# Token stage, heads and local mix of the first two chunks as plain fp32 products, and one gather for embedding row and domain number

### What is the reference?

```python
base = emb_table[token_ids]; dom = domain_map[token_ids]; out = base
for d in range(8):
    mask = (dom == d)[..., None].astype(base.dtype)
    expanded = jnp.einsum('bsd,ed->bse', base, W_exp[d])
    out = out + 0.1 * jnp.einsum('bse,de->bsd', expanded, W_proj[d]) * mask
x = layernorm(out); h = rmsnorm(x, norm1_w)
conv = causal_depthwise_conv(h, conv_w) + conv_b          # 4 taps
local = jnp.einsum('bth,oh->bto', jax.nn.silu(conv), pw_w)
q, k, v = split(jnp.einsum('bth,oh->bto', h, qkv_w), 3)   # 8 heads of 32
q, k = elu(q) + 1, elu(k) + 1
o = q * decay_scan(k * v) / sum(q * decay_scan(k))
# then: output gate, projection, mix of local and attn, residual, two feed-forward networks
```

### Which lines change?

The embedding table gets a 257th column with the domain number, so that one gather brings both; the domain numbers are then read from the gathered rows. For chunks 0 and 1 the token stage (`expand`, `correct`), the query, key and value heads, and `local_mix` become plain products of unrounded operands with the unsplit weights. The high and low parts of their operands are no longer made for these chunks; the weights are split later, before chunk 2 needs them, and the low parts wait until the plain products have read the raw weights, which lie in the same place. The normalised rows `hn` get a place that begins where the gathered rows do, with a width of 256 beside 257. The order of calls changes on ScalarE, VectorE and TensorE, in all stages.

```diff
-            v.base = at("base" + tag, base_at, [P, TT * D])
-            v.hn = v.base
+            v.rows = at("rows" + tag, base_at, [P, TT, D + 1])
+            v.row_doms = v.rows[:, :, D].bitcast(i32)
+            v.base = v.rows[:, :, 0:D]
+            v.hn = at("hn" + tag, base_at, [P, TT * D])
...
+        TOKEN_FULL, QKV_FULL, LOCAL_FULL = (0, 1), (0, 1), (0, 1)
...
-                    pool.indirect_dma_start(A[c].base[:, t * D:(t + 1) * D], None, emb,
+                    pool.indirect_dma_start(A[c].rows[:, t, :].bitcast(i32), None, emb,
...
             gather(0)
-            gather_doms(0)
             gather(1)
-            gather_doms(1)
...
             def expand(c, m):
-                pe.wait_ge(baseT_lo_ok, 2 * c + 2)
+                if c in TOKEN_FULL:
+                    pe.wait_ge(baseT_ok, 2 * c + 2)
+                    product(APS[c][m], wexp_raw, m, A[c].baseT, KD, exp_ps)
+                    return
+                pe.wait_ge(baseT_lo_ok, 2 * split_before(c, TOKEN_FULL))
                 split_product(APS[c][m], wexp_hi, wexp_lo, m * P, A[c].baseT_hi, A[c].baseT_lo).then_inc(exp_ps, 1)

             def correct(c, i):
-                pe.wait_ge(masked_lo_ok, 2 * c + 2)
-                parts = ((A[c].masked_hi, wproj_lo), (A[c].masked_lo, wproj_hi), (A[c].masked_hi, wproj_hi))
+                if c in TOKEN_FULL:
+                    pe.wait_ge(masked_ok, 2 * c + 2)
+                    parts = ((A[c].masked, wproj_raw),)
...
+            def heads(ps, c, m, done):
+                if c in QKV_FULL:
+                    pe.wait_ge(hnT_ok, 2 * c + 2)
+                    product(ps, wqkv_raw, m, A[c].x, KD, done)
...
             def local_mix(c, m):
-                pe.wait_ge(sconv_lo_ok, 2 * c + 2)
                 pe.wait_ge(vv_ok, 2 * c + m + 1)
+                if c in LOCAL_FULL:
+                    pe.wait_ge(sconv_ok, 2 * c + 2)
+                    product(APS[c][m], wpw_raw, m, A[c].sconv, KD, local_ps)
+                    return
...
+            def qkv_low_part():
+                for used in (k_ps, v_ps, q_ps):
+                    dve.wait_ge(used, 2 * len(QKV_FULL))
+                low_part(wqkv_lo, wqkv_raw, wqkv_hi, qkv_hi_ok, qkv_lo_ok)
...
@@ VectorE, the start of the list
-            low_part(wexp_lo, wexp_raw, wexp_hi, exp_hi_ok, exp_lo_ok)
-            token_lo(0, 0)
-            token_lo(0, 1)
             doms(0)
-            low_part(wproj_lo, wproj_raw, wproj_hi, proj_hi_ok, proj_lo_ok)
+            doms(1)
             mask(0, 0)
             mask(0, 1)
-            masked_split(0, 0)
-            masked_split(0, 1)
```

More of the change, by code:

```diff
@@ L350, in as32, with split_before @@
             return x.bitcast(fp32)
+        def split_before(c, in_full):
+            return len([i for i in range(c + 1) if i not in in_full])
         def up_bank(j):
@@ L718, in _ @@
             quantised(0, 0)
-            gelu_left(0, 0)
             segment_number(0, 1)
             quantised(0, 1)
+            values_in(2, 1)
+            gelu_left(0, 0)
             gelu_right(0, 0)
-            gelu_left(0, 1)
-            gelu_right(0, 1)
             segment_number(0, 2)
+            z_square(1, 0)
             quantised(0, 2)
             widen(2)
+            gelu_left(0, 1)
+            local_out(2, 0)
+            gelu_right(0, 1)
             segment_number(0, 3)
+            local_out(2, 1)
+            gate_tanh(2, 0)
             quantised(0, 3)
-            local_out(2, 0)
-            local_out(2, 1)
             gelu_left(0, 2)
+            gate_tanh(2, 1)
             gelu_right(0, 2)
[L734 to L738, removed]
             gelu_left(0, 3)
             gelu_right(0, 3)
-            z_square(1, 0)
+            segment_number(0, 4)
+            quantised(0, 4)
+            attn_out(2, 0)
             attn_out(2, 1)
-            z_square(1, 1)
             gelu_left(0, 4)
             gelu_right(0, 4)
+            z_square(1, 1)
+            quantised(0, 5)
+            quantised(0, 6)
             segment_number(0, 5)
+            gelu_left(0, 5)
+            gelu_right(0, 5)
             mix_tanh(2, 0)
             segment_number(0, 6)
[L749 to L752, removed]
+            gelu_left(0, 6)
+            gelu_right(0, 6)
+            mix_tanh(2, 1)
             quantised(0, 7)
-            mix_tanh(2, 1)
             segment_number(0, 7)
-            gelu_left(0, 6)
+            gelu_left(0, 7)
             z_mean(1)
-            gelu_right(0, 6)
             token_in(3, 0)
             token_in(3, 1)
-            gelu_left(0, 7)
             gelu_right(0, 7)
-            domain_rows(3)
             z_split(1, 0)
             z_split(1, 1)
+            domain_rows(3)
+            up_silu(1, 0)
             masked_split(3, 0)
             masked_split(3, 1)
-            up_silu(1, 0)
+            act3_split(1, 0)
             up_silu(1, 1)
+            act3_split(1, 1)
             up_silu(1, 2)
-            act3_split(1, 0)
-            act3_split(1, 1)
             act3_split(1, 2)
@@ L797, in _ @@
             queries_exp(3, 1)
+            segment_number(1, 0)
             quantised(1, 0)
-            segment_number(1, 0)
             segment_number(1, 1)
+            quantised(1, 1)
             gelu_left(1, 0)
             gelu_right(1, 0)
-            quantised(1, 1)
             quantised(1, 2)
-            segment_number(1, 2)
             gelu_left(1, 1)
             gelu_right(1, 1)
+            segment_number(1, 2)
+            segment_number(1, 3)
+            quantised(1, 3)
             gelu_left(1, 2)
-            segment_number(1, 3)
+            local_out(3, 0)
             gelu_right(1, 2)
-            quantised(1, 3)
+            segment_number(1, 4)
+            local_out(3, 1)
+            gelu_left(1, 3)
+            gelu_right(1, 3)
+            quantised(1, 4)
             widen(3)
-            segment_number(1, 4)
-            quantised(1, 4)
+            gelu_left(1, 4)
+            quantised(1, 5)
+            segment_number(1, 5)
+            gelu_right(1, 4)
             z_square(2, 0)
             z_square(2, 1)
[L817 to L823, removed]
+            segment_number(1, 6)
             quantised(1, 6)
-            segment_number(1, 5)
-            segment_number(1, 6)
             gelu_left(1, 5)
+            gelu_right(1, 5)
             gate_tanh(3, 0)
+            gelu_left(1, 6)
             gate_tanh(3, 1)
+            gelu_right(1, 6)
+            segment_number(1, 7)
+            quantised(1, 7)
             z_mean(2)
-            gelu_right(1, 5)
-            gelu_left(1, 6)
-            gelu_right(1, 6)
-            quantised(1, 7)
-            segment_number(1, 7)
+            attn_out(3, 0)
+            attn_out(3, 1)
             gelu_left(1, 7)
             gelu_right(1, 7)
-            attn_out(3, 0)
-            attn_out(3, 1)
+            mix_tanh(3, 0)
             z_split(2, 0)
-            mix_tanh(3, 0)
             z_split(2, 1)
+            up_silu(2, 0)
             mix_tanh(3, 1)
-            up_silu(2, 0)
             up_silu(2, 1)
             up_silu(2, 2)
-            z_square(3, 0)
             act3_split(2, 0)
@@ L906, in _ @@
             gelu_right(2, 6)
+            segment_number(2, 7)
+            quantised(2, 7)
             gelu_left(2, 7)
@@ L1332, in _ @@
             conv_tap(0, 1, 1)
+            conv_tap(0, 2, 0)
+            conv_tap(0, 2, 1)
+            conv_tap(0, 3, 0)
+            token_add(1, 0)
+            halo_save(0)
             token_add(1, 1)
@@ L1335, in _ @@
             token_stats(1, 1)
+            keys(0, 0)
             token_sums(1)
             token_squares(1)
[L1338 removed]
             token_variance(1)
[L1340 removed]
+            conv_silu(0, 0)
+            token_eps(1)
+            conv_tap(0, 3, 1)
+            key_value(0, 0)
             keys(0, 1)
[L1342 to L1344 removed]
+            token_norm(1, 0)
+            token_norm(1, 1)
+            conv_silu(0, 1)
+            token_y(0, 0)
             dve.wait_ge(decay_ok, 1)
             key_scans(0, 0)
[L1347 to L1348 removed]
+            key_scans(0, 1)
+            key_value(0, 1)
             queries(0, 0)
[L1350 to L1354 removed]
+            queries(0, 1)
             query_keys(0, 0)
[L1356 removed]
             query_keys(0, 1)
[L1358 to L1376 removed]
+            value_scans(0, 0)
+            value_scans(0, 1)
+            denominators(0)
+            keys(1, 0)
+            keep_kvs(0)
+            inverse_denominators(0)
+            numerators(0, 0)
+            keep_ks(0)
+            key_scans(1, 0)
+            halo_save(1)
+            conv_first(1, 0)
             numerators(0, 1)
@@ L1379, in _ @@
             normalise(0, 1)
-            keys(1, 0)
-            key_scans(1, 0)
+            keys(1, 1)
             less_value(0, 0)
-            keep_kvs(0)
-            keys(1, 1)
+            conv_first(1, 1)
+            conv_tap(1, 1, 0)
+            less_value(0, 1)
```

(167 more changed lines are left out.)

559 lines of the change are left out of this document (252 added, 307 removed).

### What does the profiler show before the change?

The page is one execution under the profiler, slowest core; times in us unless marked ns, Lnnn a source line. Parts: engine busy times, 40 slices in busy tenths (PEclk is TensorE's granted clock), DMA queues, the critical chain, the costliest instruction groups (busy, mean ns, idle before and its releaser), DMA issues.

```text
span 398.8 us, 5134 instructions
## 1 busy us (share of the span) xinstructions
PE 366.9 (92%) x1800; PEld 290.1 (73%) x1800; DVE 341.5 (86%) x643; ACT 218.3 (55%) x354; POOL 55.6 (14%) x51
## 2 busy tenths in 40 slices
PE   0667779999999999999999999999999999999994
PEld 0456567465668887765888888877588988988883
DVE  1458999999989899999998799999687557999996
ACT  3324545557452658765533559975226158959760
POOL 6721282000101017100101010001000110010000
PEclk9987979999999999999999999999999999999998
DMA  3185001003000001000000000000010000000002
GB/s 114 53 331 231 0 13 39 2 0 106 2 0 2 0 0 29 26 1 2 0 29 26 2 0 0 2 2 2 0 53 2 0 2 1 2 0 1 2 1 105
DMA packets 4905, 11.77 MB, mean 30 GB/s; under 512 B 1552, under 2 KB 1936, under 8 KB 4496
## 3 DMA queue, kind: packets, MB, share of 16 engines
q1 hardware_dynamic: 3600, 9.34, 6.2%
q0 software_dynamic: 1280, 2.11, 1.9%
HBM read 9.35 MB, written 2.10 MB: 29 GB/s over the span
## 4 chain that ended last, share of the span: by engine, by line
PE 82%; DVE 8%; POOL 4%; issue 2%; DMA 2%; ACT 2%; DVEq 0%; ACTq 0%
PE pf L1884 24%; PE pa L1884 14%; PE pf L2061 10%; PE pf L2041 5%; PE pa L1976 5%; PE pa L1877 5%; PE pa L2061 3%; PE pa L2041 2%; PE pf L1877 2%; PE pa L1890 2%; PE pf L1976 2%; POOL dom_all L400 2%; PE pa L1917 1%; DMA dom_all<-dommap,ids_sb 1%; PE pa L1949 1%
## 5 line engine op out<-in xcount | busy, mean ns | idle before, releaser
L2061 PE MATMUL pf<-wf,ring 128*128 128x256 f32 x192 | 44.5, 380 | 0.0
L2061 PEld LDWEIGHTS pf<-wf,ring 128*128 128x128 f32 x192 | 36.0, 190 | 6.8 <-issue 1.7
L411 POOL TENSOR_TENSOR msz<-msz,vecs 128x4 f32<-128x4 f32 x4 | 6.3, 1574 | 144.9 <-ACT msz L537 144.9
L554 ACT ACTIVATE sact<-pf 128x512 f32<-128x512 f32 (+1 forms) x18 | 10.7, 597 | 27.5 <-PE pf L1884 27.3
L2041 PE MATMUL pf<-w_hi,ring_r 128*128 128x256 f32 x132 | 24.5, 282 | 0.0
L2041 PE MATMUL pf<-w_lo,ring_r 128*128 128x256 f32 x72 | 20.5, 290 | 1.2 <-DVE ring_r L1199 1.2
L1884 PE MATMUL pf<-fx_hi,wup_lo 128*128 128x512 f32 x66 | 21.2, 403 | 0.0
L2041 PEld LDWEIGHTS pf<-w_hi,ring_r 128*128 128x128 f32 x132 | 20.7, 188 | 0.0
L1884 PE MATMUL pf<-fx_hi,wup_hi 128*128 128x512 f32 x66 | 20.7, 395 | 0.0
L1884 PE MATMUL pf<-fx_lo,wup_hi 128*128 128x512 f32 x66 | 20.7, 395 | 0.0
L1890 PE MATMUL pa<-idents,base 128*128 128x128 f32 x48 | 8.2, 323 | 11.7 <-DMA base<-emb,ids_sb 9.4
(11 more groups left out here) (304 smaller groups left out, 1046.3 us busy)
## 6 DMA issues: line engine op xcount, KB each, us to landing
out<-resid SPq DMA_DIRECT2D x8, 256.0 KB, 2.0
wup_lo_raw<-w_up SPq DMA_DIRECT2D x1, 1408.0 KB, 8.7
wf_lo_raw<-w_f SPq DMA_DIRECT2D x1, 1024.0 KB, 12.0
wf<-w_f SPq DMA_DIRECT2D x1, 1024.0 KB, 4.9
wqkv_lo_raw<-w_qkv SPq DMA_DIRECT2D x1, 768.0 KB, 4.3
w_lo_raw<-w SPq DMA_DIRECT2D x1, 768.0 KB, 10.1
wmix<-w_mix SPq DMA_DIRECT2D x1, 512.0 KB, 5.8
wexp_lo_raw<-w_exp SPq DMA_DIRECT2D x1, 256.0 KB, 3.1
```

The lines of the kernel that those rows point to most:

```text
L2061: mm = nc.tensor.matmul(FPS[c][t // 2][:, (t % 2) * D:(t % 2 + 1) * D], F[c].hq[:, g % 4, t * P:(t + 1) * P], wf2[:, g, :], start=(g == 0 ...
```

### What were the times without the change?

| | before |
|---|---|
| median of 3 runs | 401.81 us (400.62 to 402.12) |
| profiled execution, own time | 400.93 us |
| its span in the trace | 398.8 us |
| TensorE busy | 366.9 us (92%) |
| VectorE busy | 341.5 us (86%) |
| ScalarE busy | 218.3 us (55%) |
| GpSimd busy | 55.6 us (14%) |
| mean granted TensorE clock | 0.979 |

### What did the forecast say?

TensorE's amount of work bounds the kernel from 60 us; earlier, its waits cost time. Idle time falls 11 us, clock returns 4 to 5, products cost 8 plus 2: net gain about 5, 396.5 us, range 391 to 402 us.

### Did it help?

Change in run time: -3.3%.

| | before | after |
|---|---|---|
| median | 401.97 us (4 runs, 400.62 to 403.71) | 388.94 us (4 runs, 388.49 to 389.54) |
| ratio to before | | 0.967 (95% interval 0.963 to 0.971) |
| profiled execution, own time and span | 400.93 and 398.8 us | 389.54 and 387.7 us |
| TensorE busy | 366.9 us | 367.8 us (95%) |
| VectorE busy | 341.5 us | 330.9 us (85%) |

A forecast was written before the change was run, and what follows sets the result against it.

The forecast's parts named there:

- The forecast's own sum: Whole kernel: net gain about 5 us, written as 401.8 - 5 = 396.5 us.
- Idle time: TensorE before chunk 0's output gate: idle time, about 24 us up to 60 us, falls by about 11 us.
- TensorE's work up to the gate: Before chunk 0's output gate: changed products cost 8 us more, the clock gives back 4 to 5 us; start about 62.
- The price of one product: On TensorE: a plain product of two matmuls takes 1.81 us, six rounded ones take 1.40 us.
- The term for the clock: TensorE up to chunk 0's output gate: the clock gives back 4 to 5 us.
- the new order of the later stages moves little: Later stages: the new order of calls moves little, as TensorE has no gaps there; no size given.
- the 2 us forecast for the dearer products there: Behind chunk 0's output gate: the changed products cost TensorE 2 us more.
- The other side named: VectorE's chain for chunk 0 stays long: 6 us idle time goes, 10 us work added, about 405 us; slower 0.12.

### Why was the prediction wrong?

The forecast was 396.5 us with a range of 391 to 402 us; the measured time was 388.94 us, below the range. Direction and place were right, the size was not. Of the 7.6 us between them, 4.6 lie ahead of chunk 0's output gate (the first product with `wgate`), which started at 57.4 us where about 62 was forecast, and 1.6 behind it, where the change added 0.4 us and not 2; most of the rest is that the medians differ by 1.8 us more than the profiled executions. The forecast's own sum has a slip, as 401.8 - 5 is 396.8.

**The main cause of the measured outcome.** TensorE stands idle for 12.4 us in place of 23.8 us before chunk 0's output gate, at an unchanged 45 us of busy time (45.12 and 45.01), and the gate starts at 57.4 us in place of 68.9. Three parts bring this about together: the one gather, the plain products and the new order of calls. Every kernel that lacked one of them lost more than half of the 13.0 us gain: with the domain numbers fetched apart it took 396.5 us, with only the heads of chunks 0 and 1 split again 397.7 us, and with the old order 397.9 us. Alone, the one gather brought 5.7 us (396.4 us); leaving the sixteen low parts out of VectorE's list in the kernel before (9.4 us of its busy time) brought nothing measurable (400.9 us, ratio 0.999); extra matmuls in TensorE's waits, which lifted half of the lost clock, brought 0.3%.

**Idle time: right.** The prediction let TensorE's idle time before the output gate fall by about 11 us; it fell by 11.4. As forecast, the long wait for the domain numbers is gone (3.8 us), and chunk 1's last gather of rows is issued at 11.7 us in place of 17.1.

**TensorE's work up to the gate: the step that failed.** The prediction added 8 us for the products that become dearer there and took back 4 to 5 us for the clock, so the gate would start at about 62 us. The price of one product was right: in the trace after, a product with the raw weights takes 1.7 to 1.8 us, and 24 extra matmuls, about 5.1 us, made the changed kernel 5.2 us slower, so added work is really paid there. The Trainium skill's page "FP8 and Floating Point Precision", section "TensorE Precision Notes", says that true fp32 takes four passes through the array; the trace agrees, with 3.62 us for four plain matmuls of 512 columns (0.91 us each) against 1.40 us for six rounded ones (0.23 us each), a ratio of 3.9. The term for the clock was mis-sized. Up to the gate twenty products became dearer by 0.41 us each, 8.2 us, and yet TensorE was busy for 45.0 us where it had been 45.1: 8.3 us came back, not 4 to 5. The products' own records agree: the token products, heads and local mixes of chunks 0 and 1, of which some lie behind the gate, were busy for 43.2 us before and 44.2 us after, where 24 products times 1.40 and 1.81 us give 33.6 and 43.4 us at full rate, so that they lost 9.6 us before and 0.8 us after. In the trace of before the granted clock was 0.87, 0.79, 0.74 and 0.92 in four of the five stretches between 20 and 70 us; these shortfalls are 6.8 us, already more than the forecast took. What made up the other 1.5 us is not shown.

**Clock and idle time as separate terms of a sum.** The size was off for a deeper reason too: the prediction had no term for the order of the early calls. It followed the new order step by step, but judged only that "the new order of the later stages moves little". The order as a whole is worth 8.9 us: with all else changed and the old order kept, the kernel took 397.9 us. Ahead of the gate it is worth 6.9 us. In the old order TensorE waits 2.2 and 2.9 us for normalised rows that VectorE makes late, and the clock is 0.75 from 40 to 50 us; half of the 6.9 us is idle time (15.75 us against 12.39) and half is slower running (48.55 us busy against 45.01, with the same number of records). So here idle time and slower running came and went together. Behind the gate, by the profiled executions, the old order takes 332.4 us to the end, 2.5 us more than the kernel before (329.9), near the 2 us forecast for the dearer products there; the new order takes 330.3 us. That this stretch stayed as long as before is thus two changes that nearly cancel, of which the prediction had one; its sentence that the order of the later stages moves little missed about 2 us. Where waits are left, the clock is below 1.00 in these traces: 0.83 from 30 to 40 us behind a wait of 4.1 us, with the domain numbers fetched apart. After the change the longest wait behind the first rows is 1.1 us, and the clock is 1.00 in every stretch up to 130 us. The Trainium skill's page "TensorE: Matmul & The Clock Gate", Part 1, says that the clock is full at 2.4 GHz or halved to 1.2 GHz when the engine has been idle; the trace of before agrees, with a granted 0.50 from 28 to 30 us, right after an idle 3.8 us.

**The other side named.** As the strongest case against itself the prediction feared that VectorE's chain stays as long, only 6 us of idle time go, and the time is 405 us. VectorE was indeed full from 40 us to the gate, before and after the change. But the chain got shorter, as 12.0 us of VectorE work left it (48.4 us up to the gate before, 36.4 after) while VectorE's idle time there stayed (20.5 and 21.0 us). It has no slack after the change either: 7 extra subtractions, 4.8 us, cost 8.2 us in the changed kernel. The feared outcome did not even come in the old order (397.9 us). Its own sum, 4 us on top of 401.8, is 405.8 and not 405.

**What stays open.** Which of the three engines' new lists carries the 8.9 us was not tried, nor whether the split products could be as fast with an order made for them; the new order without the other two parts was not run either. The three losses of 7.6, 8.7 and 8.9 us were each measured with the calls in one particular place, and are not the parts' own worth in any order.

### What carries over to other kernels?

When two engines alternate on one chain, price a change by the kernel without each of its parts, not by the sum of what the parts bring alone: here each missing part cost 7.6 to 8.9 us of a gain of 13.0 us, while the one gather alone brought 5.7 us and the plain products on top of it nothing in the old order. Dearer matmuls can pay where they take work from the engine that TensorE waits for: plain fp32 heads cost TensorE 4.9 us more at full rate and, in the order of calls made for them, made the kernel 8.7 us faster. And pick a milestone, such as the start of one product: from there to the end it took 329.9 to 330.5 us in ten of the eleven kernels measured (332.4 us with the old order), so one number tells where a gain arose. The Trainium skill's page "Perfetto Trace Analysis", section "Identifying the Most-Contended Engine", advises to find the engine with the highest occupancy and to optimise that first, with TensorE judged not by its matmul time but by MFU and by the share of its weight loads. By these shares VectorE comes ahead here (86%, weight loads 73%), yet the shares did not tell what would help: 9.4 us less on VectorE alone gave nothing in the old order.

### What did the runs show of the hardware?

- A delay on VectorE was paid 1.7 times (4.8 us of work, 8.2 us of time), one on TensorE once (5.1 us, 5.2 us). The clock differed between the two: 0.74 and 0.92 in the two stretches behind the new wait, against 1.00 with the extra work on TensorE.
- The first products run slower than the granted clock tells. In the changed kernel the first eight records with the raw `wexp` took 832 ns on average (5.40 us for all) in a stretch with a clock of 1.00, later plain ones 592 to 606 ns (3.6 to 3.7 us for eight); so it cost about 1.8 us. The kernel before shows it too: 698 ns for its first rounded records, 395 to 403 ns for later ones.
- A gather of 128 rows occupied GpSimd for 0.94 to 0.95 us in nearly all of the first gathers (single ones took 1.16 and 1.47 us), and the next one started 0.30 us later, whether it brought 4 bytes a row (domain numbers) or 1,028 bytes. What is saved by one gather for two is the whole issue.
